# Gathers of the first expert layer issued a tile earlier and ahead of the scatter, and weight loads of the second dispatch spread between its stores

**Profile.** The page is one execution under the profiler, slowest core; times in us unless marked ns, Lnnn a source line. Parts: engine busy times, 40 slices in busy tenths (PEclk is TensorE's granted clock), DMA queues, the critical chain, the costliest instruction groups (busy, mean ns, idle before and its releaser), DMA issues. The chain is left out here.

```text
span 2689.5 us, 37832 instructions
## 1 busy us (share of the span) xinstructions
PE 2075.9 (77%) x11915; PEld 1525.3 (57%) x11931; DVE 1327.2 (49%) x2988; ACT 936.7 (35%) x2034; POOL 598.0 (22%) x580
## 2 busy tenths in 40 slices
PE   6997466666666611997999795579999999699687
PEld 4666243443443310665566663579999999366355
DVE  5873522222222257676777562422222222588787
ACT  3444221112112132443333122323333333355487
POOL 1210433332222255012011000122222222122000
PEclk9996688888878865998999896579999999799799
DMA  6003100000000032200000003111111111410000
GB/s 227 1 1 113 36 29 29 27 27 27 29 28 28 27 119 78 105 1 1 12 0 0 6 10 145 59 44 38 36 35 37 37 35 32 137 48 1 1 32 32
DMA packets 66898, 115.34 MB, mean 43 GB/s; under 512 B 13520, under 2 KB 50512, under 8 KB 63728
## 3 DMA queue, kind: packets, MB, share of 16 engines
q1 hardware_dynamic: 51536, 74.56, 8.0%
q0 software_dynamic: 13680, 37.37, 4.4%
q10 hardware_dynamic: 1584, 2.13, 0.3%
HBM read 82.71 MB, written 31.33 MB: 42 GB/s over the span
## 5 line engine op out<-in xcount | busy, mean ns | idle before, releaser
L1336 PEld LDWEIGHTS psum<-e_xT,e_w 128*128 128x128 f32 x2272 | 269.7, 195 | 8.4 <-ACT e_xT L1366 4.9
L1336 PE MATMUL psum<-e_xT,e_w 128*128 128x128 f32 x2272 | 270.3, 278 | 4.2 <-ACT e_xT L1366 4.2
L1373 ACT ACTIVATE e_hT<-psum,x_bt 128x128 f32<-128x128 f32 x568 | 154.6, 383 | 337.3 <-PE psum L1336 323.4
L268 POOL TENSOR_TENSOR rstd<-lnt,half 128x4 f32<-128x4 f32 (+1 forms) x72 | 81.0, 1126 | 820.0 <-DVE lnt L262 820.0
L1345 PE MATMUL psum<-m_w,e_hT 128*128 x1136 | 256.8, 379 | 0.0
L1164 PE MATMUL psum<-m_w,e_hT 128*128 x568 | 215.9, 547 | 39.7 <-issue 36.1
L1345 PEld LDWEIGHTS psum<-m_w,e_hT 128*128 128x128 f32 x1136 | 210.4, 190 | 25.7
L1277 POOL DMA_INDIRECT rows_out<-e_y,dst x106 | 111.1, 1048 | 512.0 <-DVE e_y L1227 337.0
L1394 DVE COPY e_w<-m_w 128x2048 f32 x71 | 87.1, 1227 | 239.0 <-PE psum L1336 228.5
L1227 DVE TENSOR_TENSOR e_y<-psum,x_b 128x256 f32<-128x256 f32 x71 | 30.2, 425 | 353.2 <-PE psum L1164 352.6
L1187 ACT ACTIVATE e_hT<-psum,x_bt,x_gt 128x128 f32<-128x128 f32 x284 | 107.0, 457 | 275.2 <-PE psum L1154 275.2
(11 more groups left out here) (285 smaller groups left out, 3935.0 us busy)
## 6 DMA issues: line engine op xcount, KB each, us to landing
m_w<-in_L_ffn_w SPq DMA_DIRECT2D x16, 1024.0 KB, 15.2
m_w<-in_L_ffn_w SPq DMA_DIRECT2D x16, 512.0 KB, 12.2
c_g<-rows_out SPq DMA_DIRECT2D x16, 512.0 KB, 5.0
a_ar_g<-rows_out SPq DMA_DIRECT2D x16, 512.0 KB, 5.1
x_res<-in_x SPq DMA_DIRECT2D x8, 512.0 KB, 7.1
rows_in<-x_z SPq DMA_DIRECT2D x8, 512.0 KB, 7.4
rows_in<-r_work SPq DMA_DIRECT2D x8, 512.0 KB, 3.3
out_x<-x_res SPq DMA_DIRECT2D x8, 512.0 KB, 2.9
```

The lines of the kernel that those rows point to most:

```text
L1336: mm = pe.matmul(h_b[s][:, f, :], w1[:, kk, f * P:(f + 1) * P], xT[s][:, kk, :], start=(kk == 0), stop=(kk == DC - 1))
L1373: g = act.activation(hT[s][:, f, :], h_b[s][:, f, :], ACT.Gelu, bias=bt[:, bass.ds(e * FC + f, 1)])
```

**Starting point.**

| what | value |
|---|---|
| time, median of 3 | 2682.55 us (2677.88 to 2683.99) |
| profiled execution: its own time, span | 2691.29 us, 2689.5 us |
| mean granted TensorE clock | 0.877 |
| busy: PE, PEld, DVE, ACT, POOL | 2075.9, 1525.3, 1327.2, 936.7, 598.0 us |
| gathers e_x<-rows_in, both mixtures | 142, 2.8 us from issue to landing (median) |
| loads of w1 and w2, 16 of 1 MB | 15.2 us from issue to landing (median) |
| post_b additions to x on POOL | 16 of 1.256 us, from 326.6 to 602.7 us |

**Reference program.**

```python
def _L0_ffn_ref(x, ...):                      # hidden 512, x is already layer-normed
    gates = softmax(xf @ gate_w); topw, topi = top_k(gates, 2); topw = topw / sum(topw)
    h = einsum('td,edh->teh', xf, w1) + b1
    h = gelu(_ln(h, ln1_g, ln1_b))
    y = einsum('teh,ehd->ted', h, w2) + b2
    out = einsum('ted,te->td', y, combine)
    return _ln(out + xf, ln_g, ln_b)          # ln_b is the "post_b" of the kernel

def _L2_ffn_ref(x, ...):                      # hidden 1024
    topv, topi = top_k(x @ router_w.T, 2); w = softmax(topv)
    h1 = gelu(einsum('bth,efh->btef', x, w1) + b1)
    return sum(take(einsum('btef,ehf->bteh', h1, w2) + b2, topi) * w)

x = x + _L0_ffn_ref(_layernorm(x), ...)       # after attention 0
x = x + _L2_ffn_ref(_layernorm(x), ...)       # after window attention 2
```

**Modification.** In the first expert stage the gather runs four tiles ahead of the tile in work and not three, and is issued ahead of the scatter. The additions of `post_b` move from there into the first dispatch, in 8 pieces of 128x1024, with their constant loaded there. In the second dispatch the load of w1 for expert b-1 follows the store of batch b (b from 1 to 7), and that of the last expert follows it.

```diff
@@ dispatch
+        if L == 0:
+            post_b, post_in = sb(nm + "post_b", [P, D]), sem(nm + "post_in")
...
             @block.sync
             def _(sp):
                 sp.dma_start(gate[:, :, :], k.a[f"L{L}_gate"]).then_inc(w_in, 16)
+                if L == 0:
+                    sp.dma_start(post_b[:, :], k.a["L0_ffn_ln_b"].partition_broadcast(P)).then_inc(post_in, 16)
                 for b in range(NB):
                     sp.wait_ge(z_done, b + 1)
                     sp.dma_start(k.zs[P + b * SEQ:P + (b + 1) * SEQ, :].rearrange("(t p) d -> p t d", p=P),
                                  z[b % Z].rearrange("p (t d) -> p t d", t=TPB)).then_inc(stored[b % 2], 16)
                     if b == 0:
-                        k.late(sp)
                         load_expert_constants(sp, k, L)
+                    k.late(sp, b)
...
             @block.gpsimd
             def _(pool):
+                if L == 0:
+                    pool.wait_ge(post_in, 16)
+                    for b in range(NB):
+                        pool.wait_ge(z_done, b + 1)
+                        xs = k.x[:, b * (TPB * D):(b + 1) * (TPB * D)].rearrange("p (t d) -> p t d", t=TPB)
+                        pool.tensor_tensor(xs, xs, post_b[:, None, :].to_broadcast([P, TPB, D]), ALU.add)
                 for c in range(CHUNKS):
@@ experts
-                def bias(i):
-                    xs = k.x[:, i * (2 * D):(i + 1) * (2 * D)].rearrange("p (t d) -> p t d", t=2)
-                    pool.tensor_tensor(xs, xs, post_b[:, None, :].to_broadcast([P, 2, D]), ALU.add)
-
                 for j in range(A + 1):
                     fetch_rows(pool, k, j, xin, xT_ps)
-                pool.wait_ge(k.const_in, k.consts)
                 for j in range(A):
                     root(j)
+                fetch_rows(pool, k, A + 1, xin, xT_ps)
                 for j in range(NTILES):
+                    if j + A + 2 < NTILES:
+                        fetch_rows(pool, k, j + A + 2, xin, xT_ps)
                     if j > 0:
                         send_rows(pool, k, j - 1, y, y_done)
-                    if j + A + 1 < NTILES:
-                        fetch_rows(pool, k, j + A + 1, xin, xT_ps)
                     if j + A < NTILES:
                         root(j + A)
-                    if j % 2 and j // 2 < NT // 2:
-                        bias(j // 2)
@@ build, second mixture
-            def m2_late(eng):
-                if "a1" not in todo:
+            def m2_late(eng, b):
+                if b == 0 and "a1" not in todo:
                     load_second_layers(eng, k, 2)
-                load_first_layers(eng, k, 2, range(E))
+                if b > 0:
+                    load_first_layers(eng, k, 2, (b - 1,))
+                if b == NB - 1:
+                    load_first_layers(eng, k, 2, range(b, E))
```

More of the change, by code:

```diff
@@ L1099, in experts @@
         w1, w2 = k.w1, k.w2
-        b2, bt, b1, gt, post_b = k.expert_constants
+        b2, bt = k.expert_constants[0:2]
         if norm:
+            b1, gt = k.expert_constants[2:4]
             st = [sb(f"{nm}st{s}", [P, 6]) for s in range(2)]
@@ L1536, in load_expert_constants @@
 def load_expert_constants(eng, k, L):
-    for t, (name, spread) in zip(k.expert_constants, (("b2", True), ("bt", False), ("b1", True), ("gt", False),
-                                                      ("ln_b", True))[:5 if L == 0 else 2]):
+    for t, (name, spread) in zip(k.expert_constants, (("b2", True), ("bt", False), ("b1", True), ("gt", False)
+                                                      )[:4 if L == 0 else 2]):
         src = k.a[f"L{L}_ffn_{name}"]
@@ L1551, in mixture @@
         k.expert_constants = [sb(f"x{L}_b2", [P, E * D]), sb(f"x{L}_bt", [P, E * FC])] + (
-            [sb("x0_b1", [P, E * F]), sb("x0_gt", [P, E * FC]), sb("x0_post_b", [P, D])] if L == 0 else [None] * 3)
+            [sb("x0_b1", [P, E * F]), sb("x0_gt", [P, E * FC])] if L == 0 else [])
         if L == 0:
@@ L2399, in build @@
             k.w_count = 16 * 2 * E
-            k.late = m0_weights if first_stage("m0") else nothing
+            k.late = (lambda eng, b: m0_weights(eng) if b == 0 else None) if first_stage("m0") else lambda eng, b: None
         if "a0" in todo:
```

**Predicted.** TensorE, nearly always busy, was taken to bound the first expert loop at 398 us, 247 us less. With 22 us from the second dispatch, 2682.5 - 247 - 22 = 2413 us, range 2370 to 2475.

**Effect.** The edit saved 13.3% of the run time.

The kernel after the change took 2323.37 us (median of 4; 2321.03 to 2326.09), the one before 2680.22 us beside it: a ratio of 0.867, 95% interval 0.8649 to 0.8691, or 357 us less.

What follows compares the result with a forecast made beforehand.

Steps and rivals of the forecast that it cites:

- The wait for the rows goes: First expert loop: gathers issued more than one tile ahead cover 2.8 us of landing, so 198 us of waiting go.
- TensorE's busy time: First expert loop: 414 us of work at clock 0.84 become 352 us at 0.99, 5.0 us a tile.
- What is left besides the work: First expert loop: some 46 us for the start, the end and short gaps, giving 398 us for the loop.
- The second dispatch: ScalarE's 24 us wait for a store queued behind 8 MB of weights shrinks, giving about 22 us less.
- The additions of `post_b` cost nothing in the first dispatch: Post-norm additions on GpSimd, moved into the first dispatch, run beside TensorE's work at no visible cost.
- The fear of a lower clock: First expert loop: denser TensorE granted only 0.50, its work 696 us, kernel about 2711 us; slower given 0.02.

**Why the prediction was right in direction and too small.**

**The main cause of the outcome.** Before the change TensorE stood idle in nearly each of the 71 tiles of the first expert stage (69 waits, 198 us) for rows whose gather GpSimd had issued only behind the scatter of an earlier result. Issued one tile further ahead, the gather lands in time. In the profiled executions the stage shrank from 666.2 to 325.7 us, which is 340.5 of the 370 us between their spans (the medians differ by 357). These 340.5 us are three things: 187 us of waiting for the rows, 36 us of issue time behind the waits, and 118 us of TensorE's busy time, which the waits had made longer by a lower clock. With the depth alone (gather four tiles ahead, still behind the scatter) the kernel took 2357.0 us; with the order alone 2488.4 us; before the change it took 2680 us and after it 2323.4 us. Depth and order alone were measured once each; they lie 131 us apart, and the runs of one kernel at most 17 us.

**The wait for the rows goes: right.** The prediction said that 198 us of waiting in this stage would go. After the change 11 us are left, 8.3 of them ahead of the first tile. That the gather is issued more than one tile ahead of its use holds as well: 5.3 us, with 4.2 us a tile.

**TensorE's busy time: the step that failed.** The prediction scaled the 414 us of TensorE's work in the stage by the ratio of mean granted clocks, 0.84 to 0.99, and came to 352 us. Measured were 306 us. The mean of 0.84 is taken over time, with the idle waits in it, and the trace of before shows these at 1.00: 326 of the 327 half microseconds without TensorE work from 310 to 950 us, and in one tile 1.00 in the wait, 0.59 in the 4.2 us of turn and second layer behind it, and 1.00 in layer 1. Of the 414 us of busy time between 310 and 950 us 169 us lay in half microseconds at 0.50, 197 us in those at 1.00 and 48 us in those with both. The second layer's products took 549 ns in the mean before and 391 after, layer 1's 626 and 600; a whole second layer took 1.99 us at 1.00 and 3.78 us at 0.50. Over the whole stage busy time fell from 424 to 306 us, by 118 us and not by 62. By estimate, with 242 idle us at 1.00 taken out of 666 us at 0.84, the clock in the 424 us of work was 0.75, and, if busy time goes with one over the clock, as it nearly did in these two second layers, 424 x 0.75 / 0.98 is 324 us: most of the error is the mean. The last 18 us this estimate does not account for.

**That the wait caused the low clock** was tested by itself. Five products of no use were put into each wait of the kernel before, 165 us of added work. The kernel became faster by 68 us (2614.95 against 2682.57 us, ratio 0.9749, interval 0.9725 to 0.9774). The second layer took 399 ns a product, its weight loads 194 ns and not 270, and the stage's clock was 0.99, with rows that still came late. In the trace of before the clock fell behind most waits, for 54 of the 71 second layers, and the waits ahead of these were 1.8 to 3.9 us long; the turn between took 0.44 us in most tiles, with some 0.55 us of issue behind it. In the tile at 405.67 us the turn and the first products of the second layer still ran at 1.00 (to 407.20 us), and the rest of that layer at 0.50 (407.30 to 409.87 us). In 17 tiles the second layer ran at 1.00 throughout (1.99 us at 415.99, where its neighbours took 3.20 and 3.64 us). What decides between the two kinds of tile is not shown.

**What is left besides the work: more than twice the measured.** The prediction kept 46 us for the start, the end and short gaps. Measured were 20 us. Before, the second layer had 36 us of "issue" ahead of it, half a microsecond behind each wait. In the kernel with the filled waits they stayed, at 35.9 us; with a wait in every second tile they were 19.7 us, and in the kernel after they are 0.3 us. So this price hangs on the wait and not on the clock; what the engine does in it is not shown. Together the two terms were too large by 72 us (46 in busy time, 26 in idle time). The stage came to 326 us against a forecast of 398. Counted from the 645 us that I took as its length, where its cuts give 666, the forecast gain of 247 us was short by 21 us more.

**The second dispatch: right in size, in part by luck.** Predicted were 22 us less, since a store no longer stands behind 8 MB of weights. The stage lost 21.0 us, and with this part of the change alone the kernel took 2661.67 us against 2682.57, 21 us less. ScalarE's wait for stores fell from 24.0 to 6.7 us, not to about 2 us as the forecast of 22 us less implies. The store issued behind all 8 MB had landed 23.8 us after its issue and held ScalarE for 23.7 us; between the weights of single experts the stores landed 3.3 to 7.6 us after theirs, and the longest wait is 3.0 us. The forecast came out because ScalarE's wait for TensorE's turned rows, which it did not count, fell by another 3.7 us (9.4 to 5.7).

**The additions of `post_b` cost nothing in the first dispatch: right.** The first gather was issued at 297.9 us after and 298.2 us before. In the expert loop they were not always free: with the gather ahead of the scatter but not further ahead, a tile took 6.86 us while they ran and 5.85 us behind them; with the gather further ahead it was 4.43 and 4.39 us.

**The fear of a lower clock: wrong.** The prediction named as the strongest way to a slower kernel that a denser TensorE might be granted only 0.50. Denser work had the opposite effect in the first expert stage, with TensorE busy all the time at a clock of 1.00 from 400 to 600 us. The price of 2711 us that it gave for this case also left out the 46 us of start, end and gaps that its forecast counted; with them it is about 2757 us. What the fear rested on still stands: in the second dispatch of the kernel after, from 1324 to 1339 us, TensorE is fully busy and is granted 0.50, as before. No run here shows why.

**What to carry to other kernels.**

Where TensorE waits a little in each turn of a loop, price the wait with what it does to the work behind it: read the granted clock of the work itself (0.59 behind a wait here), or the mean ns of its weight loads against those of a dense stage (270 against 190), and not the stage's mean clock (0.84). Here 222 us of idle time (36 of them issue time behind the waits) brought 118 us of busy time with them. For a gather, count from its issue to its use in GpSimd's own order of work: a place ahead of the scatter still left a wait in half the tiles, and one tile more of lookahead took the products' wait from 198 to 12 us, 8 of them ahead of the first tile.

**What the runs showed that I had not expected.**

Added work made a kernel faster: 165 us of products of no use, put where TensorE waited, took 68 us off the total. And the low clock did not show while TensorE waited but behind the wait: windows over the idle part read 1.00, and the one over the work behind it 0.59. With the gather only ahead of the scatter, the waits gathered in every second tile, 35 of 71, at 2.2 us each behind the first, and were not spread over all.
